# Transposed input rows and a folded LayerNorm in cross-attention; two issue orders shifted in the latent attention

### What is the reference?

```python
def _layernorm(x, axis=-1, eps=1e-05):
    m = jnp.mean(x, axis=axis, keepdims=True)
    v = jnp.var(x, axis=axis, keepdims=True)
    return (x - m) / jnp.sqrt(v + eps)
...
        qp = q @ Wq.T
        kv = latent_kv @ Wkv_expand.T
        k, v = jnp.split(kv, 2, axis=-1)
...
        scores = jnp.einsum('bhqd,bhkd->bhqk', qh, kh) * inv_sqrt_d
        scores = jnp.where(causal, scores, jnp.finfo(scores.dtype).min)
        attn = jax.nn.softmax(scores, axis=-1)
        out = jnp.einsum('bhqk,bhkd->bhqd', attn, vh)
        return out @ Wout.T
...
    x = x + _L0_xattn_ref(_layernorm(x, axis=-1), ctx_512, L0_xattn_Wq, L0_xattn_Wkv_expand, L0_xattn_Wout)
    x = x + _L0_attn_ref(_layernorm(x, axis=-1), ...)
    x = x + _L0_ffn_ref(_layernorm(x, axis=-1), ...)
```

### What was edited?

The host passes `x` a second time, transposed, and stage 1 loads it straight into the layout that the query product wants. ScalarE makes its high half and GpSimd its low half, one group ahead; TensorE's transposes of stage 1 and ScalarE's normalisation are gone. LayerNorm's mean is taken out of the query weights once: TensorE averages the query weights over the input features (a product with a matrix of 1/512), VectorE subtracts the averages, and the result is split. LayerNorm's 1/std is a factor of the scores, in the instruction that adds the mask. The moments of the rows are taken one tile at a time in the loop over tiles, and 1/std is computed after the keys of its own group. In stage 2 ScalarE normalises the next group's rows behind heads 9 to 12 and no longer behind 12 to 15, and TensorE makes the third and fourth rotary projections one head earlier.

```diff
-    x_in, xn = front
+    x_in, xT_in = front
+    mean_of = sb("xa_mean_of", [P, P], F32)
...
+            def load_xT(g):
+
+                if not first(g):
+                    sp.wait_ge(s["xT_lo"], g * HC)
+                src = xT_v[:, :, g * GW:(g + 1) * GW] if isinstance(g, int) else xT_v[:, :, bass.ds(g * GW, GW)]
+                sp.dma_start(xT_in[:, :, :], src).then_inc(s["xT_in"], 16)
...
-            load_x(0)
-            sp.dma_start(const[:, :], d["const"]).then_inc(s["const_in"], 16)
             load_context(0)
             for n, (name, loaded, _, _, dst) in enumerate(weights):
-                if n == 2:
-
-                    sp.wait_ge(s["w_lo"], 2)
+                if n == 1:
+
+                    sp.wait_ge(s["wq_lo"], HC)
                 sp.dma_start(dst, d[name]).then_inc(s[loaded], 16)
-                if n == 1:
-                    load_x(1)
+                if n == 0:
+                    sp.dma_start(stage[:, :, :], d["xa_WqT"]).then_inc(s["wq_in"], 16)
+                    load_xT(0)
+                    load_x(0)
+                    sp.dma_start(const[:, :], d["const"]).then_inc(s["const_in"], 16)
...
+            def x_low(g, c):
+                pool.wait_ge(s["xT_hi"], g * HC + c + 1)
+                nc.gpsimd.tensor_tensor(xT[1][:, c, :], xT_in[:, c, :], xT[0][:, c, :].bitcast(F32),
+                                        ALU.subtract).then_inc(s["xT_lo"], 1)
...
                 subtract(g, 0)
+                if ahead:
+                    x_low(g + 1, 0)
+                    x_low(g + 1, 1)
                 subtract(g, 1)
+                if ahead:
+                    x_low(g + 1, 2)
+                    x_low(g + 1, 3)
                 normalise(g, 0)
                 subtract(g, 2)
+                if ahead:
+                    context_low(g + 1)
                 normalise(g, 1)
                 subtract(g, 3)
-                if ahead:
-                    context_low(g + 1)
...
-            def x_high(g, t):
-                act.wait_ge(s["xT_mm"], g * TG + t + 1)
-                nc.scalar.copy(xT[0][:, :, t * P:(t + 1) * P],
-                               ring[t][:, :].rearrange("p (c q) -> p c q", c=HC)).then_inc(s["xT_hi"], 1)
+            def x_high(g, c):
+                act.wait_ge(s["xT_in"], g * 16 + 16)
+
+                if not first(g):
+                    act.wait_ge(s["q_mm"], g * HC)
+                nc.scalar.copy(xT[0][:, c, :], xT_in[:, c, :]).then_inc(s["xT_hi"], 1)
...
-                    if t >= 2 and ahead:
-                        normalise(g + 1, 2 * t - 4)
-                        normalise(g + 1, 2 * t - 3)
+                    if t < 2 and ahead:
+                        x_high(g + 1, 2 * t)
+                        x_high(g + 1, 2 * t + 1)
...
+            def centre():
+
+                dve.wait_ge(s["mean_mm"], 1)
+                for m in range(HC):
+                    part = stage[:, :, m * P:(m + 1) * P]
+                    nc.vector.tensor_tensor(part, part, ring[3][:, m * P:(m + 1) * P].unsqueeze(1).broadcast_to([P, HC, P]),
+                                            ALU.subtract).then_inc(s["centred"], 1)
+                    if m:
+                        query_weight_low(m - 1)
+                query_weight_low(HC - 1)
...
-                nc.vector.tensor_tensor(sc[:, t % 2], s_ps[t % 2][:, :].rearrange("p (h k) -> p h k", h=NH),
-                                        mask.unsqueeze(1).broadcast_to([P, NH, S]), ALU.add).then_inc(s["s_read"], 1)
+                nc.vector.scalar_tensor_tensor(sc[:, t % 2], s_ps[t % 2][:, :].rearrange("p (h k) -> p h k", h=NH),
+                                               rstd[:, t:t + 1], mask.unsqueeze(1).broadcast_to([P, NH, S]),
+                                               ALU.mult, ALU.add).then_inc(s["s_read"], 1)
...
-                for t in range(TG):
-                    x_low(g, t)
-                if back:
                     turn(g - 1, 2)
...
-                if ahead:
-                    moments(g + 1)
                 if first(g):
-                    weight_low(2)
+                    for t in range(TG):
+                        moments(g, t)
+                scale(g)
...
                     if t >= 2:
                         turn(g, t - 2)
+                    if ahead:
+                        moments(g + 1, t)
                     if back:
                         add(g - 1, t)
-                    if t == 0 and ahead:
-                        variance(g + 1)
-                    if t == 1 and ahead:
-                        scale(g + 1)
...
+            def average():
+
+                pe.wait_ge(s["averaging"], 1)
+                pe.wait_ge(s["wq_in"], 16)
                 for c in range(HC):
-                    last = nc.tensor.transpose(ring[t][:, c * P:(c + 1) * P], xn[:, t, c * P:(c + 1) * P], ident)
-                last.then_inc(s["xT_mm"], 1)
+                    last = nc.tensor.matmul(ring[3][:, :], mean_of[:, :], stage[:, c, :], start=c == 0, stop=c == HC - 1)
+                last.then_inc(s["mean_mm"], 1)
...
-                for t in range(TG):
-                    transposes(g, t)
...
-                    if h >= NH - TG and ahead:
-                        normalise(g + 1, h - (NH - TG))
+                    if h in (9, 10, 11, 12) and ahead:
+                        normalise(g + 1, h - 9)
...
-                absorbed(g, 3, 7)
+                absorbed(g, 3, 6)
                 rope_queries(g, 2)
-                absorbed(g, 7, 10)
+                absorbed(g, 6, 9)
                 rope_queries(g, 3)
-                absorbed(g, 10, 14)
+                absorbed(g, 9, 14)
```

More of the change, by code:

```diff
@@ L146, in cross_attention @@
     x_v = d["x"].rearrange("(g t p) d -> g p t d", t=TG, p=P)
+    xT_v = d["xT"].rearrange("(c p) t -> p c t", p=P)
     x1_v = x1_dram.rearrange("(g t p) d -> g p t d", t=TG, p=P)
@@ L176, in cross_attention @@
     tmp = sb("xa_tmp", [P, TG], F32)
-    nbias = sb("xa_nb", [P, TG], F32)
     ring = [pb(f"xa_ring{i}", [P, H], F32) for i in range(4)]
@@ L184, in cross_attention @@
     k_ps = [s_ps[0], s_ps[1], pv_ps, out_ps]
-    names = """const_in wkv_in wq_in wo_in x_in ctx_in xres_in x1_out zeroed w_hi w_lo moments stats xn ctx_hi ctx_lo
-        xT_mm xT_hi xT_lo q_mm q_sb k_mm k_bd v_mm v_sb s_mm s_read s_max s_sub s_exp s_rec s_prob pT expanded
+    names = """const_in wkv_in wq_in wo_in x_in xT_in ctx_in xres_in x1_out zeroed averaging mean_mm centred wq_hi wq_lo w_hi w_lo moments stats ctx_hi ctx_lo
+        xT_hi xT_lo q_mm q_sb k_mm k_bd v_mm v_sb s_mm s_read s_max s_sub s_exp s_rec s_prob pT expanded
         pv_mm o_hi o_lo out_mm x1 ln_step sm_step settled""".split()
@@ L191, in cross_attention @@
     weights = [("xa_WkvT", "wkv_in", wkv[0][:, :], wkv[1][:, :], xres[:, 0:2, :].rearrange("p a b -> p (a b)")),
-               ("xa_WqT", "wq_in", wq[0][:, :, :], wq[1][:, :, :], stage[:, :, :]),
                ("xa_WoutT", "wo_in", wo[0][:, :, :], wo[1][:, :, :], stage[:, :, :])]
@@ L216, in load_x @@
                 if not first(g):
-                    sp.wait_ge(s["xn"], g * TG)
+                    sp.wait_ge(s["moments"], g)
                 sp.dma_start(x_in[:, :, :], group_of(x_v, g)).then_inc(s["x_in"], 16)
+            def load_xT(g):
[3 more added lines that the diff above has]
+                sp.dma_start(xT_in[:, :, :], src).then_inc(s["xT_in"], 16)
             def load_context(g):
@@ L235, in residual @@
                 sp.dma_start(xres[:, :, :], group_of(x_v, g)).then_inc(s["xres_in"], 16)
-            load_x(0)
-            sp.dma_start(const[:, :], d["const"]).then_inc(s["const_in"], 16)
             load_context(0)
             for n, (name, loaded, _, _, dst) in enumerate(weights):
-                if n == 2:
-                    sp.wait_ge(s["w_lo"], 2)
+                if n == 1:
+                    sp.wait_ge(s["wq_lo"], HC)
                 sp.dma_start(dst, d[name]).then_inc(s[loaded], 16)
-                if n == 1:
-                    load_x(1)
+                if n == 0:
[3 more added lines that the diff above has]
+                    sp.dma_start(const[:, :], d["const"]).then_inc(s["const_in"], 16)
             residual(0)
+            load_xT(1)
+            load_x(1)
             load_context(1)
+            load_xT(2)
             load_x(2)
@@ L251, in _ @@
             with sp.Fori(2, G - 1) as g:
+                load_xT(g + 1)
                 load_x(g + 1)
@@ L257, in _ @@
             residual(G - 2)
-            sp.wait_ge(s["xn"], G * TG)
+            sp.wait_ge(s["moments"], G)
             sp.wait_ge(s["x1_out"], 16)
@@ L270, in _ @@
         def _(pool):
+            nc.gpsimd.memset(mean_of[:, :], 1.0 / H).then_inc(s["averaging"], 1)
             nc.gpsimd.memset(kbd[:, :, :, :], 0.0).then_inc(s["zeroed"], 1)
+            def x_low(g, c):
+                pool.wait_ge(s["xT_hi"], g * HC + c + 1)
```

(82 more changed lines are left out.)

### Where does the old version spend its time?

How to read it: one execution, slowest core, us unless ns; L and a number is a source line. 1 busy time by engine, 2 the same in 40 slices (tenths; PEclk the granted TensorE clock), 3 DMA queues, 4 the chain that set the end, 5 groups by cost and what they waited for, 6 DMA issues and landing times. The chain is left out here.

```text
span 1994.3 us, 30417 instructions
## 1 busy us (share of the span) xinstructions
PE 1773.7 (89%) x10004; PEld 1340.7 (67%) x10005; DVE 1023.3 (51%) x2021; ACT 814.7 (41%) x1471; POOL 508.9 (26%) x431
## 2 busy tenths in 40 slices
PE   5999998599999999949999999999842799999995
PEld 4777776577777777618888888888632566666663
DVE  6776775457877766654344344333349422222221
ACT  4777675445455545333332233232134133222221
POOL 3222221024333334310000000000015244444443
PEclk9999999799999999979999999999876899999998
DMA  3221122422323333464344244234142255555553
GB/s 133 72 92 68 68 75 98 150 70 80 99 85 89 89 110 89 132 203 91 90 119 109 73 122 122 56 111 118 42 188 103 52 92 94 95 89 91 93 92 61
DMA packets 105660, 194.83 MB, mean 98 GB/s; under 512 B 11024, under 2 KB 30224, under 8 KB 103184
## 3 DMA queue, kind: packets, MB, share of 16 engines
q1 hardware_dynamic: 89488, 156.51, 25.6%
q0 software_dynamic: 16128, 37.76, 10.7%
HBM read 114.02 MB, written 63.44 MB: 89 GB/s over the span
## 5 line engine op out<-in xcount | busy, mean ns | idle before, releaser
L1666 DVE TENSOR_TENSOR lv_oT<-lv_pv,lv_oT 128x512 fp32r<-128x512 f32 x128 | 88.1, 690 | 266.0 <-ACT lv_oT L1556 265.4
L1556 ACT CAST lv_oT<-lv_pv 128x512 fp32r<-128x512 f32 x128 | 75.1, 588 | 344.5 <-PE lv_pv L1808 344.5
L114 PE MATMUL lv_out<-lv_wvo,lv_oT 128*128 128x512 f32 x512 | 202.3, 395 | 0.0
L116 PE MATMUL lv_out<-lv_wvo,lv_oT 128*128 128x512 f32 x512 | 201.8, 394 | 0.0
L115 PE MATMUL lv_out<-lv_wvo,lv_oT 128*128 128x512 f32 x512 | 201.3, 393 | 0.0
L2022 POOL DMA_INDIRECT out<-ex_y,ex_to_row x72 | 114.4, 1589 | 200.4 <-DMA out<-ex_y,ex_to_row 140.0
L1518 POOL COPY front<-lv_x 128x512 f32<-128x512 f32 x32 | 18.5, 618 | 551.5 <-DMA out<-front 474.7
L2237 DVE TENSOR_TENSOR ex_gated<-ex_gu_ps,ex_gated 128x256 f32<-128x256 f32 x72 | 30.6, 425 | 223.0 <-ACT ex_gated L2094 223.0
L2311 PE MATMUL ex_y_ps<-ex_wd,ex_aT 128*128 x288 | 137.6, 600 | 2.0 <-issue 1.2
L114 PE MATMUL ex_gu_ps<-ex_wgu,ex_hT 128*128 x288 | 120.9, 420 | 12.6 <-issue 9.6
L2101 ACT ACTIVATE ex_y<-ex_y_ps,ex_share 128x512 f32<-128x512 f32 x72 | 49.6, 689 | 177.3 <-DMA out<-ex_y,ex_to_row 160.6
(11 more groups left out here) (310 smaller groups left out, 4396.6 us busy)
## 6 DMA issues: line engine op xcount, KB each, us to landing
lv_probs<-probs SPq DMA_DIRECT2D x96, 256.0 KB, 3.9
ls_qr<-ls_turned SPq DMA_DIRECT2D x128, 128.0 KB, 2.4
probs<-ls_parts SPq DMA_DIRECT2D x64, 256.0 KB, 2.4
front<-in_x SPq DMA_DIRECT2D x8, 1024.0 KB, 5.4
xa_xres<-in_x SPq DMA_DIRECT2D x8, 1024.0 KB, 5.3
front<-x SPq DMA_DIRECT2D x8, 1024.0 KB, 5.9
lv_xres<-x SPq DMA_DIRECT2D x8, 1024.0 KB, 8.0
h<-front SPq DMA_DIRECT2D x8, 1024.0 KB, 5.0
```

The source lines that it names most:

```text
L114: nc.tensor.matmul(out, a[0], b[0], start=first, stop=False)
L116: return nc.tensor.matmul(out, a[1], b[0], start=False, stop=last)
L1556: nc.scalar.copy(oT[0][:, t % 2, :, b * S:(b + 1) * S], pv_ps[b % 2][:, :].rearrange("p (h q) -> p h q", h=NH)).then_inc(s["o_hi"], 1)
L1666: nc.vector.tensor_tensor(oT[1][part], pv_ps[b % 2][:, :].rearrange("p (h q) -> p h q", h=NH), oT[0][part].bitcast(F32), ALU.subtract).the ...
```

### How fast was the old version?

| what | before |
|---|---|
| time, median of 3 | 1988.89 us |
| profiled execution | 1996.2 us, span 1994.3 us |
| TensorE matmul busy | 1773.7 us (89%) |
| VectorE busy | 1023.3 us (51%) |
| ScalarE busy | 814.7 us (41%) |
| GpSimd busy | 508.9 us (26%) |
| stretch 60 to 300 us (stage 1) | TensorE 232.65 of 240 us, granted clock 1.00 |
| stretch 400 to 820 us (stage 2) | TensorE 407.95 of 420 us, granted clock 1.00 |

### What did the forecast say?

TensorE was taken to bound both changed stages; 16 (stage 1 boundaries) + 4 (row waits) + 7 (stage 2) = 27 us off 1988.9 gives 1962 us, with 1949 to 1976 us expected in eight cases of ten.

### What happened to the run time?

Run time went down by 0.73%.

The changed kernel takes 1974.88 us (median of five runs, 1971.42 to 1978.49) against 1992.89 us for the kernel before in the same comparison (1986.78 to 1995.27). The ratio is 0.9927, with a 95% interval of 0.99 to 0.9955: 14.5 us less by the ratio, where 27 us had been forecast.

What follows compares the result with a forecast made beforehand.

Steps and rivals of the forecast that it cites:

- the last term: Stage 2: 1.0 us less in each of seven groups, 7 us off in all.
- the group boundary: Stage 1: 1.67 us of transposes and a 0.58 us wait go in seven later groups, 16 us off.
- the waits for normalised rows: Stage 1: TensorE's waits for these rows, 5.5 us in two places, go; 4 us of them counted.
- The start: Kernel start: a new query-weight chain against the normalisation and transposes lost; zero, give or take 3 us.
- GpSimd and VectorE in the loop: Stage 1 groups: GpSimd's 5 us of low halves and VectorE's 0.6 us moments per tile do not reach TensorE.
- the step that failed: Stage 2, first score product: its rotary queries' DMA comes at best some 1.3 us earlier; 1.0 us a group counted.
- The strongest way to a slower kernel: Stage 1: GpSimd delays softmax, VectorE's moments delay additions; TensorE loses over 4 us a group, about 2005 us; slower 0.03.

### Why was the prediction wrong?

The forecast was 27 us off, to 1962 us: 16 us from transposes and waits that leave the seven later groups of stage 1, 4 us from waits for normalised rows, and 7 us from stage 2. Measured were 1974.88 us, ratio 0.9927, 14.5 us less, a time just below the upper end of the range that went with the forecast (1949 to 1976 us). The main cause of the difference is the last term, which had the wrong sign: stage 2 became 6.6 us longer between the two traces, and 9.6 us longer than with its old orders under the new stage 1 (520.8 against 511.2 us). There the third rotary projection, issued one head earlier, made ScalarE's copy of head 6 late, and with it the high half of a probability tile that stands behind this copy in ScalarE's fixed order; VectorE waited 2.70 us a group for that half and TensorE 1.6 us for VectorE. With the old orders of stage 2 put back the kernel took 0.9877 of the time before, which is 24.6 us less. That is 10 us better than the whole change, and is the worth of the new stage 1 as a time. By the traces stage 1 ends 22.0 us earlier in the changed kernel, and 20.9 us earlier in the kernel with the old orders; a further 3.0 us of that kernel lie in stage 2, whose code is that of before and which ran there at a higher granted clock (0.89 against 0.87 in its last group).

For stage 1 alone 20 us were forecast. That this is near the 20.9 to 22.0 us is in part luck: one term was too small and another too large, as follows, and they nearly cancel.

**Stage 1, the group boundary: the mechanism was right, the size too small.** The prediction took 1.67 us of transposes and 0.58 us of a wait out of every later group, 2.25 us. The query products came 3.43 us closer (40.72 to 37.29 us). The rest had been in the same trace: TensorE also waited 0.7 us in each group for the low half of the outputs, and this went too:

```profile
PE xa_out L114 <- DVE xa_oT L496: 4.4, 6, 0.7
```

That row is of the kernel before, waits of TensorE from 60 to 300 us. The reason stands in the timeline of the same kernel: ScalarE's high half of the outputs was ready at 163.38 us, but VectorE was computing 1/std between the tiles, from 162.36 to 164.48 us, and made the low half only behind it; TensorE went on at 165.38 us:

```profile
164.32 0.16 DVE L452 SCALAR_TENSOR_TENSOR xa_nb<-xa_mv,xa_rstd 128x4 f32<-128x4 f32 x1
164.64 0.69 DVE L496 TENSOR_TENSOR xa_oT<-xa_pv,xa_oT 128x512 fp32r<-128x512 f32 x1 [0.15 <-DVE xa_nb L452]
```

In the new kernel VectorE computes 1/std after the keys, with only the short moments instruction left between the tiles. Transposes and the two waits make 2.98 us. The remaining 0.45 us are nearly all what a stop costs beside the wait that is listed. Matmuls of 0.39 us that follow one another start 0.23 us apart. The first query product started 0.97 us behind the last key matmul, which is 0.74 us more and not 0.58 us, and its second matmul came after 0.34 us, 0.11 us late; the stop at the outputs and the end of the transposes cost another 0.07 and 0.08 us. Over the six periods between the second and the last group it came to 244.20 - 223.76 = 20.4 us, against the 16 us that were forecast for seven.

**Stage 1, the waits for normalised rows: the term was too large.** The forecast counted 4 us here. The waits, both at the first boundary between groups, went, but another took their place: TensorE stood 8.04 us there, until 49.60 us, for the low half of the context. GpSimd was idle for 15.71 us until VectorE's first maximum of the scores reached it at 39.26 us, and from then on worked without a gap, with four low halves of rows (L288, 5.0 us) ahead of the context's (L293). In GpSimd's timeline of the changed kernel:

```profile
39.26 1.05 POOL L298 TENSOR_TENSOR xa_sc<-xa_sc,xa_max 128x512 f32<-128x512 f32 x1 [15.71 <-DVE xa_max L500]
40.27 2.52 POOL L288 TENSOR_TENSOR xa_xT<-front,xa_xT 128x512 fp32r<-128x512 f32 x2
...
43.74 2.49 POOL L288 TENSOR_TENSOR xa_xT<-front,xa_xT 128x512 fp32r<-128x512 f32 x2
...
48.19 1.27 POOL L293 TENSOR_TENSOR xa_cT<-xa_ctx,xa_cT 128x512 fp32r<-128x512 f32 x1
```

From the last score products of the first group to the query products of the second it was 15.48 us (41.93 to 57.41) and is 14.40 us (40.48 to 54.88): 1.1 us won, where the two terms together had put 2.25 + 4 us on this boundary. How much of the wait would stay without the four low halves ahead was not tried.

**The start: near the zero that was put on it.** The forecast put the start at zero, give or take 3 us, for a new chain over the query weights against the transposes that go. The first query product came 2.6 us earlier, of which 1.4 us were left at the last scores of that group. At the other end, from the last group's query products to stage 2, 0.9 us were lost again (73.2 and 74.2 us).

**GpSimd and VectorE in the loop: right for the later groups.** The forecast expected GpSimd's 5 us more of work and VectorE's moments not to reach TensorE. In the later groups they do not: TensorE has no wait from 60 to 300 us.

**Stage 2: the step that failed.** The prediction said that the first score product of a group hangs on the rotary queries' DMA, that this DMA comes up to one head of TensorE work (1.3 us) earlier once the projections are issued one head earlier, and that this gives 1.0 us a group. It put nothing on the way there, and so left out ScalarE, whose instructions are placed by the numbers of the heads. The high half of the second probability tile stands behind the copy of head 6. With the third projection moved ahead of head 6 that copy waits for the projection too, the high half comes late, VectorE waits 2.7 us for it, and TensorE, which may not overwrite the third projection before the rotary products have read it, waits 1.6 us ahead of the fourth, in each of seven groups (11.2 us in all). So the projections, moved to come earlier, held TensorE up. Four kernels with the new stage 1 show it. With the projections alone shifted, a group took 58.0 us and the kernel 0.9944 of the time before; with the normalisation alone shifted, 55.8 us and 0.9867; with neither, 56.3 us and 0.9877. And with both shifted and only that high half, with the exponential behind it, moved from head 6 to head 5, a group took 54.8 to 54.9 us: the wait was gone, stage 2 was 21.1 us shorter than in the changed kernel, and the whole kernel took 0.9815 of the time before. With ScalarE's order moved along, the earlier projections do give what had been hoped for: 56.3 to 54.85 us a group is 1.5 us, where 1.0 us had been forecast, and some 0.5 us of it are those of the shifted normalisation.

The Trainium skill says the same of the queue in its page "PSUM — Partial Sum Buffer", section "Engine vs sequencer instructions": the queues of ScalarE, VectorE and GpSimd are strictly first in, first out. The trace agrees: the transposed probabilities were ready at 569.9 us, ScalarE was idle from 568.8 to 572.3 us, and the high half began at 572.79 us, behind the copy of head 6.

**The side on which it could have ended.** The strongest way to a slower kernel was seen in stage 1, with GpSimd holding up the softmax by its fixed order, and TensorE losing over 4 us a group. In the later groups this did not come; once, at the first boundary, GpSimd's order had its part in TensorE's 8.04 us. What came in every group was of that kind, an engine whose fixed order holds others up, but in the other stage and on the other engine.

### What carries over to other kernels?

When one engine's order is shifted against the others, write down for each of the others what stands behind the moved instruction in its own fixed order, and which of those results somebody needs early; an engine that is busy half of the time, as ScalarE was in stage 2 of the kernel before (213.33 of 420 us), can still be the one that is late. Where instructions are placed by loop index ("behind head 6"), they keep their index when the work around them moves, and not their time. When a change has two independent parts, time each alone: here a gain of 22 us hid a loss of 7 to 10 us, and one moved pair of ScalarE instructions turned that loss into a gain of 11 us (499.7 us for stage 2 against 511.2 us with its old orders).

### What did the runs show of the hardware?

The half microsecond a group that the shifted normalisation is worth comes, as the traces read, from two instructions that meet on VectorE and GpSimd at the end of a group. With the old place of the normalisation VectorE starts first, by 0.03 us, and GpSimd takes 1.82 us (start us, duration us; timeline of the kernel with stage 2 as it was):

```profile
584.79 0.69 DVE L1126 TENSOR_TENSOR ls_parts<-ls_pT,ls_parts 128x512 fp32r<-128x512 f32 x1 [0.69 <-ACT ls_parts L916]
584.82 1.82 POOL L851 TENSOR_TENSOR ls_turned<-ls_rot 128x512 f32<-128x512 f32 x1
...
586.66 2.39 SPq L798 DMA_DIRECT2D ls_qr<-ls_turned  x4
```

With the normalisation shifted alone ScalarE's high half comes 0.2 us later against GpSimd's work, GpSimd starts first, and it is VectorE that takes longer, 1.67 us:

```profile
585.54 1.30 POOL L851 TENSOR_TENSOR ls_turned<-ls_rot 128x512 f32<-128x512 f32 x1
585.72 1.67 DVE L1126 TENSOR_TENSOR ls_parts<-ls_pT,ls_parts 128x512 fp32r<-128x512 f32 x1 [0.89 <-ACT ls_parts L916]
...
586.86 2.39 SPq L798 DMA_DIRECT2D ls_qr<-ls_turned  x4
```

The DMA behind GpSimd is the one that TensorE waits for, and it is issued 0.02 us after GpSimd's end in both kernels, so who starts first decides over 0.5 us of every group. The Trainium skill has the rule in its page "SBUF — State Buffer", section "SBUF: two separate sides": an instruction of VectorE with two inputs in SBUF and an instruction of GpSimd that reads SBUF exclude each other, and the one that starts first holds the pair of ports until it ends. The trace agrees: 0.69 and 1.82 us in one order, 1.30 and 1.67 us in the other. The changed kernel has both orders in its one trace, from 460 to 805 us: six times VectorE starts first, and its instruction takes 0.69 us and GpSimd's 1.81 to 1.82 us; six times GpSimd starts first, and its instruction takes 1.30 to 1.31 us and VectorE's 1.67 to 1.68 us. That the order of these two alone makes the half microsecond was read from the traces; no run changed only that.
